# First-pass scores one step further ahead in two attentions, and fp32r scores over stacked parts in the latent attention

## The chip, the cores and the metric

The kernel is one launch on one core of a Trainium2 chip. The metric is device time in microseconds (us) from the first to the last instruction of an execution; lower is better.

## The reference, cut to what matters

Eight layers run one after the other on x, four batches of 512 tokens of 256 channels. The change touches the first and the seventh; the others (two-of-eight expert layers, two linear attentions, two expert-choice layers) stay as they are.

```python
# layer 1, full attention: 16 heads of 16
q, k, v = heads(x @ Wq.T), heads(x @ Wk.T), heads(x @ Wv.T)
out = softmax(q k^T / 4) v ;  x = x + merge(out) @ Wo.T
# layer 7, causal attention over a 64-wide latent
absorbed_k = (W_q @ W_uk).reshape(16, 16, 64)
c_kv = layernorm(x @ Wd_kv.T) * gamma + beta
scores = einsum(einsum(heads(x), absorbed_k), c_kv) / 4, masked to keys <= query
out = (softmax(scores) (c_kv @ W_uv.T)) @ W_o.T ;  x = x + out
```

x stands layer-normed before each. All is float32.

## The kernel before, in words

Both attentions run batch by batch (`it`, 0 to 3), in each batch over four groups of four heads (`hg`), and in each group over four key tiles of 128 (`kt`). One step (hg, kt) has two kinds of scores.

- First-pass scores (`scores`, L864 and L1252) have queries on partitions and find each query's maximum: `maximum` on DVE reads the bank. They are made one group ahead: while group hg is attended to, those of group `after` = hg + 1 run, one query tile a step, four heads a tile. The latent attention's causal tile of query tile qi is (qi + 1) x 128 wide; it takes the tiles in the order 3, 2, 1, 0, so a step is 512, 384, 256, then 128 wide, as its second-pass scores are.
- Second-pass scores (`scores_t`, L978 and L1364) have keys on partitions, with the maximum already subtracted, because it was added to the queries as an extra row. ACT takes the exponential (L1099, L1480), in the latent attention POOL clears the masked triangle (`affine_select`, L1178) and only then may `values` (L987, L1375) multiply by v.

When all 16 maxima of a group are there, `negate_max` (DVE) puts their negative into slots, `turn_max` (four PE transposes, L891, L1277) turns them, and `put_max` (DVE, L897, L1283) adds them to the group's queries. Before, these three come after step kt = 3, and on PE's queue the end of a group reads: `qk` (the projections of a later group's queries and keys), `turn_max`, `values` of tile 3, and a wait for `put_max`; then the next group begins.

The precision differs. The full attention keeps queries and keys as rounded fp32r parts stacked in 32 rows of a head (`qa`, `qb`, `ka`, `kb`), so that one score is two fp32r matmuls. Its `keep_qk` is four ACT operations (L1238 to L1241) that free the two banks of `qk`; `mask_qk` two more (L1244, L1245) after the exponentials of kt = 0; `split_qk` two on POOL (L1249, L1250) after those. The latent attention has plain fp32: one fp32 matmul a score (two instructions in the trace), `keep_qk` of two ACT operations (L860, L861), no mask and no split.

Engines take their queues in order. PE's banks: ring A has four (second-pass scores, `qk`, v), ring D three (first-pass scores, transposes, denominators, latent), ring O one (output of `values`). A bank is filled again only when its reader has released it. `beside` puts smaller work in certain steps: denominators of group hg - 1 at kt = 1, reciprocals at kt = 2. The next batch's layer norm is seven DVE steps in group 0 (two a step); its transposes stand at (1, 0), its latent projection at (1, 1), the latent's layer norm on DVE from (1, 1) to (2, 1) (`LATENT_AT`), the latent's transposes at (2, 2), where PE waits for their copy (L2824). A first block before the loop does group 0's first pass alone. After group 3 PE makes denominators (L1007), the output projection (L1023) and the next batch's v (L2833), in the rows and windows below called the tail.

Of the kernel before, what the change touches and what calls it, by code (L numbers as in the profile page):

```python
# [29 lines left out]
P = 128  # L30
# [790 lines left out]
LATENT_AT = {(1, 1): (0, 1), (1, 2): (1, 2), (1, 3): (2, 4), (2, 0): (4, 6), (2, 1): (6, 9)}  # L821


def causal_attention(nc, c, loads, w):
# [5 lines left out]
    qs = sb("qs", [P, HG, T])  # L830
    ks = sb("ks", [P, HG, T])
    mx = sb("mx", [P, NT, HJ])
# [11 lines left out]
    ones_row = c.small[:, c.at["ones_row"]:c.at["ones_row"] + 1]  # L844
# [4 lines left out]
    tiles = range(NT)[::-1]  # L849
    y_banks = c.banks[2:4]  # L850
    turn_at = (1, 0)
# [6 lines left out]
    def keep_qk(act, it, hg):  # L858
# [12 lines left out]
    def maximum(dve, it, hg, qi, j):  # L871
# [7 lines left out]
            mx[:, qi, j:j + 1])  # L879
        ins.then_inc(D.free.s, 1)  # L880

    def negate_max(dve, it, hg):
        dve.wait_ge(D.free.s, D.released(it, "max", hg, tiles[-1], MAX_ORDER[-1]))
        nc.vector.tensor_scalar(slots[:, :, :, 0], mx, -1.0, None, ALU.mult).then_inc(c.max_ready.s, 1)
# [9 lines left out]
    def put_max(dve, it, hg):  # L894
        dve.wait_ge(D.full.s, D.may_read(it))
        bank = D.read("turn", hg)
        nc.vector.tensor_tensor(qs[:, hg, :], qs[:, hg, :], bank[:], ALU.add).then_inc(D.free.s, 1)  # L897

    A.open(4)
    D.open(w.first_uses + max_uses, whole=False)  # L900
    c.first_step.open(w.first_links)
    c.max_ready.open(1)
    c.kt_ready.open(1)
    with nc.Block() as block:
        @block.tensor
        def _(pe):
# [8 lines left out]
            pe.wait_ge(A.free.s, A.released(0, "k", 0))  # L915
# [4 lines left out]
            pe.wait_ge(A.free.s, A.released(0, "k", 1))  # L920
            pe.wait_ge(D.free.s, D.released(0, "turn", 0))

        @block.scalar
        def _(act):
            act.wait_ge(c.s_small.s, 16)
            keep_qk(act, 0, 0)
            keep_qk(act, 0, 1)

        @block.vector
        def _(dve):  # L930
# [9 lines left out]
            negate_max(dve, 0, 0)  # L940
            put_max(dve, 0, 0)

        @block.gpsimd
        def _(pool):
# [4 lines left out]
            nc.gpsimd.memset(v[:, :, :, 0:1], 1.0).then_inc(c.set_up.s, 1)  # L949

# [3 lines left out]
    for k in (A, D, c.first_step, c.max_ready):  # L954
        k.close(1)
# [9 lines left out]
    c.max_ready.open(HG)  # L965
    c.os_ready.open(HG)
# [3 lines left out]
    c.ve.open(LN_LINKS + w.links)  # L970
    with nc.Block() as block:
        @block.tensor
        def _(pe):
            for it in turns(fills=(A, D, O)):
# [4 lines left out]
                def scores_t(hg, kt, pair):  # L979
                    q0 = kt * P  # L980
                    pe.wait_ge(A.free.s, A.may_fill(it, 2))
                    for j in (2 * pair, 2 * pair + 1):
                        bank = A.fill("s", hg, kt, j)
                        mm = nc.tensor.matmul(bank[:, q0:T], ks[head_rows[j], hg, kt * P:(kt + 1) * P],  # L984
                                              qs[head_rows[j], hg, q0:T], start=True, stop=True)
# [43 lines left out]
                def beside(hg, kt):  # L1029
# [16 lines left out]
                for hg in range(HG):  # L1046
                    after = (hg + 1) % HG
                    for kt in range(NT):
                        scores_t(hg, kt, 0)
                        if hg and kt == 0:  # L1050
                            pe.wait_ge(A.free.s, A.released(it, "k", after))
                        scores(pe, it, after, tiles[kt], MAX_ORDER[0])
                        scores(pe, it, after, tiles[kt], MAX_ORDER[1])
# [4 lines left out]
                        scores(pe, it, after, tiles[kt], MAX_ORDER[2])  # L1058
                        scores_t(hg, kt, 1)
                        scores(pe, it, after, tiles[kt], MAX_ORDER[3])  # L1060
                        beside(hg, kt)
                    if hg == 2:
                        pe.wait_ge(c.xt_moved.s, c.xt_moved.at(it, 1))
                    qk(pe, it, (hg + 2) % HG)
# [2100 lines left out]
```

## Time and profile before

| | us |
|---|---|
| median of 3 runs (2749.47 to 2757.79) | 2753.08 |
| the profiled execution | 2759.75 |
| its span | 2757.7 |
| PE busy in the span | 2385.3 (86%) |
| DVE busy | 1443.3 (52%) |
| ACT busy | 797.7 (29%) |
| POOL busy | 741.2 (27%) |

Times in the trace are from the span's start. The full attention's loop lies at 52.5 to 408 us, the latent attention's at 2331 to 2676 us. PE is the matmul engine, PEld its weight loads; a PE row's time is modelled and includes the drain, so the distance of two starts says what a pass takes.

### The profile page before, as it was taken

How to read it: one execution, taken by the hardware profiler on the slowest of the kernel's cores; microseconds unless marked ns; L12 is line 12 of the kernel's file. 1: busy time of each engine (PE TensorE's matmuls, PEld its weight loads, DVE VectorE, ACT ScalarE, POOL GpSimd, SP SyncE). 2: the span in 40 equal slices, each digit the busy share in tenths (PEclk: the TensorE clock that was granted, in tenths of full speed). 3: DMA queues.
4: the chain of work that ended last, by engine and by line, in shares of the span. 5: the costliest groups of instructions: out<-in, count | busy, mean ns of one | idle time of the engine just before them, and what ended most of it. 6: DMA issues, size and time to landing. Idle time of an engine off the chain costs nothing. (4 is left out here: it accounts for less than half of the span.)

```text
span 2757.7 us, 38736 instructions
## 1 busy us (share of the span) xinstructions
PE 2385.3 (86%) x13872; PEld 1667.5 (60%) x13872; DVE 1443.3 (52%) x4329; ACT 797.7 (29%) x1375; POOL 741.2 (27%) x927
## 2 busy tenths in 40 slices
PE   6999983968999999759489999999999766999985
PEld 3445443754656566547377888888888643545553
DVE  4576655337464747443454333333344565566566
ACT  3565552430101111234222222222232011333330
POOL 1111115224453545343211222222221100222220
PEclk9999995998999999869789999999999786999997
DMA  4940005231000000143300000000000000000000
GB/s 161 332 124 1 1 24 191 84 106 77 1 1 0 1 1 1 62 167 89 128 28 16 15 2 16 16 1 16 16 1 1 1 27 0 1 1 1 1 1 31
DMA packets 70473, 120.30 MB, mean 44 GB/s; under 512 B 4688, under 2 KB 61520, under 8 KB 68240
## 3 DMA queue, kind: packets, MB, share of 16 engines
q1 hardware_dynamic: 63472, 99.15, 11.3%
q0 software_dynamic: 6816, 18.69, 1.8%
q8 instruction: 116, 1.90, 0.3%
q14 instruction: 69, 0.57, 0.1%
HBM read 61.38 MB, written 56.44 MB: 43 GB/s over the span
## 5 line engine op out<-in xcount | busy, mean ns | idle before, releaser
L2072 PE MATMUL banks<-lin_parts 128*128 128x512 f32 x1152 | 306.5, 412 | 19.3 <-DVE lin_parts L2328 15.8
L2263 DVE TENSOR_TENSOR lin_rows<-banks,back 128x512 f32<-128x512 f32 x128 | 88.6, 692 | 390.8 <-PE banks L2085 390.7
L2072 PEld LDWEIGHTS banks<-lin_parts 128*128 128x128 f32 x1152 | 212.4, 193 | 76.0 <-issue 31.6
L1263 DVE TENSOR_REDUCE back<-banks 128x1 f32<-128x512 f32 x272 | 172.5, 685 | 80.2 <-PE banks L1257 78.5
L2393 POOL TENSOR_TENSOR lin_rows<-lin_rows,back 128x256 f32<-128x256 f32 x112 | 82.5, 736 | 454.8 <-ACT back L2226 453.3
L1866 POOL TENSOR_TENSOR lin<-lin 128x512 f32<-128x512 f32 x80 | 101.5, 1269 | 240.3 <-DVE lin L1803 240.3
L868 PE MATMUL banks<-back 32*128 32x128 f32 (+3 forms) x544 | 153.7, 497 | 13.3 <-DVE back L877 13.1
L1679 PE MATMUL banks<-xt,back 128*128 128x512 f32 x320 | 149.2, 610 | 9.9 <-PEq L417 9.9
L1480 ACT ACTIVATE back<-banks 128x1024 f32<-128x1024 f32 x128 | 128.8, 1033 | 66.5 <-PE banks L1372 66.5
L1780 ACT ACTIVATE lin<-banks 128x512 f32<-128x512 f32 x64 | 38.2, 597 | 344.0 <-PE banks L1728 205.8
L488 PE MATMUL banks<-moe_weights,moe_parts 128*128 x468 | 130.4, 415 | 0.5 <-DVE moe_parts L738 0.4
L877 DVE CUSTOM_DVE_ANT_0 back<-banks,back 128x384 f32<-128x384 f32 (+3 forms) x272 | 129.4, 481 | 0.0
L1099 ACT ACTIVATE back<-banks 128x1024 f32<-128x1024 f32 (+3 forms) x128 | 88.9, 703 | 132.7 <-PE banks L984 132.7
L618 POOL DMA_INDIRECT results<-moe x78 | 74.8, 959 | 186.5 <-ACT moe L591 186.5
L1741 PE MATMUL banks<-lin_late,lin 128*128 128x256 f32 x512 | 117.3, 382 | 8.0 <-DVE x L1832 5.2
L984 PE MATMUL banks<-back 32*128 32x128 f32 (+3 forms) x512 | 114.8, 485 | 8.5 <-DVE back L897 4.9
L2226 ACT ACTIVATE back<-banks 128x256 f32<-128x256 f32 x112 | 43.0, 384 | 267.6 <-PE banks L2120 267.6
L2135 PE MATMUL banks<-lin_late,lin_rows 128*128 128x256 f32 x512 | 118.8, 386 | 0.0
L868 PEld LDWEIGHTS banks<-back 32*128 32x128 f32 x544 | 69.2, 195 | 80.6 <-DVE back L877 57.1
L1741 PEld LDWEIGHTS banks<-lin_late,lin 128*128 128x128 f32 x512 | 96.1, 190 | 32.9 <-DVE x L1832 10.1
L1679 PEld LDWEIGHTS banks<-xt,back 128*128 128x128 f32 x320 | 61.5, 198 | 79.8 <-issue 78.7
L1256 PE MATMUL banks<-qk_parts 32*128 32x512 f32 x272 | 104.5, 503 | 5.5 <-DVE back L1263 5.1
(318 smaller groups left out, 5244.8 us busy)
## 6 DMA issues: line engine op xcount, KB each, us to landing
sorted_rows<-empty_tile SPq DMA_DIRECT2D x16, 2064.0 KB, 19.6
moe<-ffn SPq DMA_DIRECT2D x16, 768.0 KB, 5.3
moe<-sorted_rows SPq DMA_DIRECT2D x78, 129.0 KB, 2.1
moe<-results SPq DMA_DIRECT2D x16, 512.0 KB, 4.9
back<-p_raw SPq DMA_DIRECT2D x8, 1024.0 KB, 5.2
lin_late<-p_late SPq DMA_DIRECT2D x2, 2048.0 KB, 9.3
back<-p SPq DMA_DIRECT2D x1, 3600.0 KB, 16.4
back<-p SPq DMA_DIRECT2D x2, 1792.0 KB, 8.3
```

The source lines that it names most:

```text
L488: mm = nc.tensor.matmul(bank[:], xp[:, j % X_SLOTS, a, kd * P:(kd + 1) * P], split[:, bass.ds(w + (b * UNIT + kd * 2 * F2), 2 * F2)], star ...
L868: nc.tensor.matmul(bank[:, 0:n], qs[head_rows[j], hg, qi * P:(qi + 1) * P], ks[head_rows[j], hg, 0:n], start=True, stop=True).then_inc(D.f ...
L877: ins = nc.vector.tensor_tensor_reduce(w.scratch[:, turn, 0:n], bank[:, 0:n], w.mask[:, T - n:T], 1.0, -3e38, ALU.add, ALU.max, mx[:, qi, ...
L984: mm = nc.tensor.matmul(bank[:, q0:T], ks[head_rows[j], hg, kt * P:(kt + 1) * P], qs[head_rows[j], hg, q0:T], start=True, stop=True)
L1256: nc.tensor.matmul(bank[:], qa[head_rows[j], hg, mine], ka[head_rows[j], hg, :], start=True, stop=False)
L1263: nc.vector.tensor_reduce(mx[:, qi, j:j + 1], bank[:], AX, ALU.max).then_inc(D.free.s, 1)
L1480: nc.scalar.activation(pt[:, (kt % 2) * 2 + pair, :, :], two[:, :, :], ACT.Exp, scale=0.25).then_inc(A.free.s, 2)
L1679: mm = nc.tensor.matmul(bank[:], w[:, kd, :], c.xt[:, kd, :], start=(kd == 0), stop=(kd == KD - 1))
L1741: mm = nc.tensor.matmul(bank[:, (i % 2) * DM:(i % 2 + 1) * DM], ot[:, h, i * P:(i + 1) * P], wo[:, g * HQ + h, :], start=(h == 0), stop=(h ...
L1866: nc.gpsimd.tensor_tensor(dst, rot[:, r % 2, 0, :], rot[:, r % 2, 1, :], ALU.add)\
L2072: mm = nc.tensor.matmul(bank[:], wp[:, a, m, kd, r * P:(r + 1) * P], xp[:, b, x, kd, :], start=((a, x, kd) == (0, 0, 0)), stop=((a, x, kd) ...
L2135: mm = nc.tensor.matmul(bank[:, (i % 2) * DM:(i % 2 + 1) * DM], gt[:, w % 2, r, i * P:(i + 1) * P], wo[:, 2 * u + r, :], start=(r == 0), s ...
```

## The change

In both attentions first-pass scores run one step further ahead: step (hg, kt) does the next tile, and step (hg, 3) does the first tile of group hg + 2. `negate_max` moves to the end of kt = 2, `turn_max` to the end of kt = 3, ahead of `qk` on PE's queue, and `put_max` behind the maxima of kt = 3. The maxima get two buffers. The first block makes four scores more.

In the latent attention queries and keys become stacked fp32r parts, with the helpers of the full attention: `keep_qk` of four ACT operations, `mask_qk` and `split_qk`. POOL's split stands behind the masks of kt = 0. `qk` is made three groups ahead, so the next batch's norm, transposes and latent are moved up, and x^T is copied by ACT at (1, 0). The widest tile stays first (tile order 0, 3, 2, 1, shifted by one).

```diff
-LATENT_AT = {(1, 1): (0, 1), (1, 2): (1, 2), (1, 3): (2, 4), (2, 0): (4, 6), (2, 1): (6, 9)}
+LATENT_AT = {(1, 0): (0, 2), (1, 1): (2, 5), (1, 2): (5, 9)}
 # causal_attention
-    tiles = range(NT)[::-1]
+    tiles = (0, 3, 2, 1)
-    turn_at = (1, 0)
+    turn_at = (0, 3)
-        nc.scalar.activation(qs[:, hg, :], A.read("q", hg)[:], ACT.Identity)
-        nc.scalar.activation(ks[:, hg, :], A.read("k", hg)[:], ACT.Identity, bias=ones_row)\
-            .then_inc(A.free.s, 2)
+        nc.scalar.activation(signed[:], q[:], ACT.Identity, scale=plus_minus)
+        nc.scalar.activation(q_low[:], q[:], ACT.Identity, scale=lower)
+        nc.scalar.activation(ka[:, hg, :], key[:], ACT.Identity)
+        nc.scalar.activation(k_up[:], key[:], ACT.Identity, bias=ones_rows, scale=upper).then_inc(A.free.s, 2)
+    def mask_qk(act, it, hg):
+        nc.scalar.activation(qb[:, hg, :], signed.bitcast(F32), ACT.Identity, scale=upper)
+        nc.scalar.activation(k_hi[:], ka[:, hg, :].bitcast(F32), ACT.Identity, scale=upper).then_inc(c.qk_masked.s, 1)
+    def split_qk(pool, it, hg, k):
+        pool.wait_ge(c.qk_masked.s, c.qk_masked.at(it, k))
+        nc.gpsimd.tensor_tensor(qa[:, hg, :], q_low[:], signed.bitcast(F32), ALU.add)
+        nc.gpsimd.tensor_tensor(kb[:, hg, :], k_up[:], k_hi[:], ALU.subtract).then_inc(c.qk_parts.s, 1)
     # scores (scores_t alike)
-        nc.tensor.matmul(bank[:, 0:n], qs[head_rows[j], hg, qi * P:(qi + 1) * P], ks[head_rows[j], hg, 0:n],
-                         start=True, stop=True).then_inc(D.full.s, 1)
+        nc.tensor.matmul(bank[:, 0:n], qa[head_rows[j], hg, mine], ka[head_rows[j], hg, 0:n], start=True, stop=False)
+        nc.tensor.matmul(bank[:, 0:n], qb[head_rows[j], hg, mine], kb[head_rows[j], hg, 0:n],
+                         start=False, stop=True).then_inc(D.full.s, 1)
     # first block, PE (full_attention alike)
             turn_max(pe, 0, 0, 1)
+            pe.wait_ge(c.qk_parts.s, c.qk_parts.at(0, 2))
+            for j in MAX_ORDER:
+                scores(pe, 0, 1, tiles[0], j)
     # loop, PE (full_attention alike, without the last lines on the latent)
+                        group, tile = (hg + 1 + (kt + 1) // NT) % HG, tiles[(kt + 1) % NT]
-                        scores(pe, it, after, tiles[kt], MAX_ORDER[0])
+                        scores(pe, it, group, tile, MAX_ORDER[0])
                         beside(hg, kt)
+                        if kt == NT - 1:
+                            turn_max(pe, it, after, hg + 1)
-                    qk(pe, it, (hg + 2) % HG)
-                    turn_max(pe, it, after, hg + 1)
+                    qk(pe, it, (hg + 3) % HG)
                     values(hg, NT - 1)
-                    if (hg, kt) == (1, 1):
+                    if (hg, kt) == (1, 0):
                         w.project_latent(pe, it)
-                    if (hg, kt) == (2, 2):
+                    if (hg, kt) == (1, NT - 1):
                         w.turn_latent(pe, it)
     # loop, ACT
+                        if kt == 0:
+                            mask_qk(act, it, (hg + 2) % HG)
-                        if (hg, kt) == (2, 0):
+                        if (hg, kt) == (1, 0):
                             nc.scalar.activation(flat(c.xt[:]), flat(w.next_xt[:]), ACT.Identity)
     # loop, DVE (full_attention alike, its norm steps stay two a step)
                         beside(hg, kt)
+                        if kt == NT - 2:
+                            negate_max(dve, it, after, c.ve)
+                        if kt == NT - 1:
+                            put_max(dve, it, after)
-                        for step in norm[:2]:
+                        for step in norm[:3 if kt == 0 else 2]:
                             norm.pop(0)()
-                    negate_max(dve, it, after)
-                    put_max(dve, it, after)
     # loop, POOL
                         ins.then_inc(c.sum_ready.s, 1)
+                        if kt == 0:
+                            split_qk(pool, it, (hg + 2) % HG, hg + 1)
```

## Rows read from the trace of the kernel before

**Rows 1.** Windows: length, busy us (instructions) by engine, PE clock, DMA; both loops.

```profile
52.50:408.00 355.50, 336.53 (x2135) 173.01 (x2134) 221.73 (x473) 196.90 (x254) 56.38 (x48) 0.98 0.34 102
2331.00:2676.00 345.00, 316.50 (x2121) 175.02 (x2120) 212.62 (x1072) 124.45 (x193) 86.07 (x272) 0.93 0.00 1
```

**Rows 2.** Timeline, start and us: end of a group in the full attention.

```profile
177.13 0.17 DVE L1267 TENSOR_SCALAR qk_parts<-back 128x16 fp32r<-128x16 f32 x1
...
179.26 0.60 PE L1277 MATMUL banks<-small_pack,back 128*128 128x128 f32 x4
...
179.79 1.06 PE L1383 MATMUL banks<-back 128*32 128x512 f32 x8
...
180.78 0.51 PE L1370 MATMUL banks<-qk_parts 32*128 32x512 f32 x2
...
181.12 0.39 PE L1372 MATMUL banks<-qk_parts 32*128 32x512 f32 x1
...
181.81 0.61 ACT L1488 ACTIVATE back<-banks 128x512 f32<-128x512 f32 x1
...
182.29 1.97 ACT L1480 ACTIVATE back<-banks 128x1024 f32<-128x1024 f32 x2
...
183.39 0.50 PE L1370 MATMUL banks<-qk_parts 32*128 32x512 f32 x2 [0.31 <-ACT back L1480]
...
185.55 1.27 POOL L1249 TENSOR_TENSOR qk_parts<-back,qk_parts 128x512 fp32r<-128x512 f32 x1 [14.69 <-DVE back L1263]
```

**Rows 3.** Waits of the full attention's denominators (line L1394): us, times.

```profile
  ACT back L1488: 16.6, 8
```

**Rows 4.** Timeline: first block of the full attention.

```profile
25.98 0.69 ACT L1238 ACTIVATE qk_parts<-banks,small_pack 128x512 fp32r<-128x512 f32 x1
...
32.39 0.51 PE L1256 MATMUL banks<-qk_parts 32*128 32x512 f32 x3 [0.23 <-POOL qk_parts L1250]
...
33.26 10.28 DVE L1263 TENSOR_REDUCE back<-banks 128x1 f32<-128x512 f32 x16 [17.60 <-PE banks L1257]
```

**Rows 5.** Timeline: first block of the latent attention.

```profile
2312.35 0.60 ACT L860 ACTIVATE back<-banks 128x512 f32<-128x512 f32 x1 [60.00 <-PE banks L2830]
...
2314.95 1.13 PE L868 MATMUL banks<-back 32*128 32x512 f32 x6
```

**Rows 6.** Windows: batch 1 of the latent attention, groups 0 to 3 and the tail.

```profile
2418.01:2431.25 13.24, 11.99 (x89) 5.94 (x88) 11.55 (x67) 5.99 (x10) 4.22 (x16) 1.00 0.00 1
2431.25:2450.30 19.05, 18.15 (x141) 9.84 (x141) 13.53 (x70) 7.24 (x11) 5.26 (x18) 1.00 0.01 3
2450.30:2471.42 21.12, 18.45 (x121) 9.34 (x120) 14.63 (x71) 7.77 (x11) 5.12 (x16) 0.83 0.00 0
2471.42:2488.15 16.73, 16.30 (x120) 8.41 (x116) 9.63 (x52) 7.25 (x11) 5.33 (x17) 0.90 0.00 1
2488.15:2503.28 15.13, 13.39 (x72) 10.09 (x68) 3.83 (x12) 3.17 (x7) 1.58 (x3) 1.00 0.00 1
```

**Rows 7.** Timeline of that batch: group 0's end, then group 3 and its end.

```profile
2431.64 1.38 DVE L218 TENSOR_SCALAR xn<-x,mv,rstd 128x256 f32<-128x256 f32 x4
...
2476.22 0.70 PE L984 MATMUL banks<-back 32*128 32x512 f32 x2 [0.43 <-DVE back L897]
...
2476.75 0.59 PE L984 MATMUL banks<-back 32*128 32x512 f32 x2
...
2479.53 0.19 POOL L1176 TENSOR_TENSOR pool_spare<-small_pack 128x1 f32<-128x1 f32 x1 [0.43 <-ACT back L1099]
2479.67 0.41 POOL L1178 TENSOR_SCALAR_AFFINE_SELECT back<-back 128x256 f32<-128x256 f32 x1
...
2484.24 0.85 PE L996 MATMUL banks<-back 128*32 128x384 f32 x8
...
2489.97 0.60 PE L891 MATMUL banks<-small_pack,back 128*128 128x128 f32 x4
...
2491.89 1.06 PE L1007 MATMUL banks<-small_pack,back 128*128 128x4 f32 x8 [0.96 <-ACT back L1108]
```

More of the change, by code:

```diff
@@ L896, in put_max @@
         bank = D.read("turn", hg)
[L897 to L901, printed above, removed]
+        nc.vector.tensor_tensor(qb[:, hg, :], qb[:, hg, :].bitcast(F32), bank[:], ALU.add).then_inc(D.free.s, 1)
+    A.open(6, whole=False)
+    D.open(w.first_uses + max_uses + HJ, whole=False)
+    c.first_step.open(w.first_links + 1)
     c.max_ready.open(1)
+    c.qk_masked.open(2)
+    c.qk_parts.open(2)
     c.kt_ready.open(1)
@@ L925, in _ @@
             act.wait_ge(c.s_small.s, 16)
-            keep_qk(act, 0, 0)
-            keep_qk(act, 0, 1)
+            for hg in range(2):
+                keep_qk(act, 0, hg, hg)
+                act.wait_ge(A.free.s, A.released(0, "k", hg))
+                mask_qk(act, 0, hg)
+            keep_qk(act, 0, 2, 2)
         @block.vector
@@ L939, in _ @@
                     maximum(dve, 0, 0, qi, j)
-            negate_max(dve, 0, 0)
+            negate_max(dve, 0, 0, c.first_step)
             put_max(dve, 0, 0)
+            for j in MAX_ORDER:
+                maximum(dve, 0, 1, tiles[0], j)
         @block.gpsimd
@@ L1048, in _ @@
                     for kt in range(NT):
+                        group, tile = (hg + 1 + (kt + 1) // NT) % HG, tiles[(kt + 1) % NT]
                         scores_t(hg, kt, 0)
-                        if hg and kt == 0:
-                            pe.wait_ge(A.free.s, A.released(it, "k", after))
-                        scores(pe, it, after, tiles[kt], MAX_ORDER[0])
-                        scores(pe, it, after, tiles[kt], MAX_ORDER[1])
+                        if kt == NT - 1:
+                            pe.wait_ge(c.qk_parts.s, c.qk_parts.at(it, hg + 1))
+                        scores(pe, it, group, tile, MAX_ORDER[0])
+                        scores(pe, it, group, tile, MAX_ORDER[1])
                         if (hg, kt) == (0, 1):
@@ L1305, in _ @@
             turn_max(pe, 0, 0, 1)
+            pe.wait_ge(c.qk_parts.s, c.qk_parts.at(0, 2))
+            for j in MAX_ORDER:
+                scores(pe, 0, 1, 0, j)
             pe.wait_ge(A.free.s, A.released(0, "k", 2))
-            pe.wait_ge(D.free.s, D.released(0, "turn", 0))
+            pe.wait_ge(D.free.s, D.released(0, "max", 1, 0, MAX_ORDER[-1]))
         @block.scalar
@@ L1327, in _ @@
             put_max(dve, 0, 0)
+            for j in MAX_ORDER:
+                maximum(dve, 0, 1, 0, j)
         @block.gpsimd
@@ L1441, in _ @@
                             values(hg, kt - 1)
-                        scores(pe, it, after, kt, MAX_ORDER[2])
+                        scores(pe, it, *ahead, MAX_ORDER[2])
                         scores_t(hg, kt, 1)
-                        scores(pe, it, after, kt, MAX_ORDER[3])
+                        scores(pe, it, *ahead, MAX_ORDER[3])
                         beside(hg, kt)
+                        if kt == NT - 1:
+                            turn_max(pe, it, after, hg + 1)
                     qk(pe, it, (hg + 3) % HG)
-                    turn_max(pe, it, after, hg + 1)
                     values(hg, NT - 1)
```

115 lines of the change are left out of this document (74 added, 41 removed).

## The prediction, made before the changed kernel was run

> **What bounds the kernel now.** I read the windows of the two loops first, then the waits line by line, then the timeline of a group's end in each loop, last the first blocks.
>
> In the windows the reader is to see that no engine is full in either loop: in the latent attention PE is busy 316.5 of 345 us, DVE 212.6, ACT 124.5, POOL 86.1, and PE's busy time holds drains and matmuls running side by side [rows 1]. So order and waits set the time, and I look for what ends last at a group's end.
>
> In the full attention (the timeline) `qk` ends at 179.26, PE turns the maxima until 179.79 and does `values`, and the next group's scores start at 180.78 and end about 181.5 (0.51 and 0.39, started 0.34 apart). Their exponential starts only at 182.29: ACT is still moving `qk`'s banks (its copy of O starts at 181.81). PE's next scores, at 183.39, wait for that exponential [rows 2]. So ACT, counted from `qk`'s end, ends the boundary: 182.29 - 179.26 = 3.03 us. `turn_max` (0.53) and `put_max` lie beside it. After group 3 the denominators wait for ACT too, 16.6 us in 8 waits [rows 3].
>
> In the latent attention `qk` takes 1.82 us at full clock (the window border 2488.15 to 2489.97), and the next group's scores do wait for `put_max` (0.43 before 2476.22) [rows 6, 7]. That wait is what the change takes away; at 12 such ends it is 5 us.
>
> **The change part by part.** The sum is made against the profiled execution, 2759.75 us, which is 6.67 us above the median 2753.08; I put the difference on the median.
>
> *A. The full attention's loop.* No work is removed; three things move. `turn_max` now stands ahead of `qk` on PE, so `qk`, ACT's chain and the exponential that PE waits for all come 0.53 us later, at 12 group ends and, through the denominators, 4 tails: 16 x 0.53 = 8.5 us [rows 2, 3]. What `put_max` no longer delays is nothing, since ACT is late there anyway. `negate_max` (three operations of 0.17, 0.5 with their waits) moves from a place beside `qk` to between the maxima of kt = 2 and 3 [rows 2]. In groups 1 to 3 I cost it at nothing, as PE is at `values` then; if that cover is gone it costs 0.5 each, 6 us. In group 0 DVE also carries the norm, and there it delays the last maxima: 4 x 0.5 = 2 us. A = 10.5 (8.5 to 16.5).
>
> *B. Its first block* makes four maxima more, 10.28 / 16 = 0.64 each [rows 4]: 2.6 us.
>
> *C. The latent first block* gets the split: in the full attention the first scores start 32.39 - 25.98 = 6.4 us after ACT's first operation, in the latent one 2314.95 - 2312.35 = 2.6 [rows 4, 5]: +3.8. Four maxima of 128 columns come on top; no more than B's 2.6 and no less than nothing, I take 1.1 as they are a quarter as wide. C = 4.9 (3.8 to 6.4).
>
> *D. The latent loop.* What it gains on PE: a 512-wide score pair takes 0.53 + 0.59 = 1.12 us from start to end in fp32 [rows 7], 0.34 + 0.39 = 0.73 as stacked fp32r [rows 2]. That is 0.39 each time PE gets to scores, twice a step. Narrower fp32r pairs of this kind are not in the trace; between 0 and 0.39, I scale with the width: 0.3, 0.2, 0.1. So up to 2.0 us a group (0.8 to 3.1). I now go through batch 1, whose windows are cut at the first scores and at each `qk` [rows 6], at full clock, counting the new cuts at `turn_max`.
>
> - Group 0 is DVE's (busy 11.55 of 13.24). Scores are ready 0.4 earlier, but ahead of the maxima of kt = 3 now stand the norm's last step, which lay beside `qk` (1.38), and `negate_max` (0.5); then the eight transposes of xn, two times 0.53, ahead of `turn_max`. 13.24 - 0.4 + 1.9 + 1.0 = 15.7 [rows 2, 6, 7].
> - Groups 2 and 3 have no norm and no latent left. From the cut: `turn_max` 0.53 and `qk` 1.82 make 2.35. By the full attention POOL's split starts 185.55 - 179.26 = 6.29 after `qk`'s end, since ACT does two exponentials and the mask first, and takes 2 x 1.27 [rows 2]; only then come POOL's two masks of kt = 1, 0.19 + 0.41 each [rows 7]. `values` of kt = 1 is free at 2.35 + 6.29 + 2.54 + 1.2 = 12.4, more than a microsecond after PE could be there. From it to the next `qk` were 2488.15 - 2484.24 = 3.9 [rows 7], less 0.2: 16.1. Before: 21.12 and 16.73, the first with the latent's end in it.
> - Group 1 gets all of the latent. DVE's busy time in groups 1 and 2 over twice group 3's is 13.53 + 14.63 - 2 x 9.63 = 8.9; 1.3 of it (two bank copies of about B's 0.64) goes to group 0. 9.6 + 7.6 = 17.2 of DVE work [rows 6], which starts after `turn_max`, `qk`, `values` (some 0.5) and the first pair, 3.6; with 0.4 for the hand-over of the latent's transposes, 21.2. Before: 19.05.
> - The tail starts 0.53 later, and ACT has the longer `keep_qk`: from `qk`'s end to the denominators were 1.92 [rows 7], in the full attention 182.42 - 179.26 = 3.16 [rows 2]. 15.13 + 0.53 + 1.24 = 16.9.
>
> Sum 86.0, against 85.3 before. What PE gains is eaten by ACT's four more operations, POOL's split and the DVE work that no longer lies beside `qk`. But the sum has full clock throughout, and batch 1 had not: the granted clock was 0.83 and 0.90 of 2.4 GHz in groups 2 and 3, so 7 and 3 us at 1.2 GHz. A `qk` there takes 1.8 more. With two such in a batch it is 89.6. PE waits no less after the change, so I take three quarters of that, 88.7. The mean batch before was 345 / 4 = 86.25 [rows 1]. D = 4 x 2.45 = 9.8 (-1 to 21: full clock throughout; half clock as before and a microsecond more in groups 2 and 3).
>
> A + B + C + D = 10.5 + 2.6 + 4.9 + 9.8 = 27.8; 2753.08 + 27.8 = 2781 us. Ends: 8.5 + 2.6 + 3.8 - 1 = 14 and 16.5 + 2.6 + 6.4 + 21 = 46; both highest at once is unlikely, so the forecast's own range is 2767 to 2796.
>
> **The rivals.**
>
> *PE carries the latent attention.* If the three engines' extra work lies beside PE, as PE's 316.5 of 345 suggests, 16 groups save 2.0 each, 32 us; and if the 0.53 in the full attention goes into some other wait, only B and C stand against it: -32 + 7.5 = -24.5, 2729 us. For it: DVE is the releaser of PE's first-pass scores, and it is fed earlier. Against it: ACT is what PE waits for after `qk` already in the full attention, and POOL's split was never ahead of a masked triangle there. It decides from the point where `values` of kt = 1 doesn't wait for POOL.
>
> *It cancels.* The turned maxima hide in the full attention (A = 0), the latent loop comes out at full clock (D = -1): 2.6 + 4.9 - 1 = +6.5, 2760 us. Against it: PE starts `qk` right behind the last scores, with no wait to hide in.
>
> *The clock falls more often.* PE was at half clock in some of the latent attention's stalls, 0.93 over the loop against 0.98 in the full attention, where it waits less [rows 1]. If the new stalls at `values` and at `qk`'s banks bring it down at all four `qk` of a batch instead of two, that is 2 x 1.8 x 4 = 14 us over the sum with two (31), 2798 us. The Trainium skill ("TensorE: Matmul & The Clock Gate", section "Why this matters for your kernels") says that idle gaps between bursts of matmuls bring the clock back to half; the trace's lower clock in the loop with more waiting agrees with that. It speaks against a change that makes matmuls shorter and leaves the waits.
>
> **How the numbers follow.** Forecast 0.50, PE carries 0.20, it cancels 0.15, the clock 0.15. I call a difference within 0.3% (8.3 us) no change, about what a measurement of this kernel can tell. Faster: 0.20, from the first rival. Same: 0.15. Slower: 0.65. The range reaches over the second and third rival, 2745 to 2804, and leaves out most of the first.
>
> **What would show it.** Right: in the full attention the exponential of kt = 0 still starts about 3.0 us after `qk`'s end, `turn_max` stands between the last scores and `qk`, and the loop is some 10 us longer than 355.5. In the latent loop POOL's first operation of kt = 1 starts after the split, `values` of kt = 1 waits for POOL, group 0 and group 1 are longer, group 2 shorter. Wrong: PE is at `values` of kt = 1 after POOL is done, or the latent loop is well below 340 us; then PE's passes were the bound. If the full attention's loop is not longer, the step that fails is A.

## The result, and the profile after

The changed kernel takes 2862.56 us (median of 4 runs, 2858.10 to 2868.45); beside it the kernel before took 2754.67 on the same chip. The ratio is 1.0395, with a 95% interval of 1.0369 to 1.0421. Forecast was 2781 us, range 2745 to 2804: the sign was right, the size not. The profiled execution took 2860.68 us, 100.9 over that of before.

Windows of after over both loops (length, busy us with instructions by engine, the column before the last two is PE's granted clock), for [rows 1]:

```profile
55.68:425.56 369.88, 338.61 (x2120) 170.74 (x2116) 219.25 (x472) 196.02 (x252) 56.46 (x48) 0.95 0.35 98
2357.72:2777.35 419.63, 347.96 (x2112) 205.24 (x2106) 228.46 (x1104) 159.63 (x256) 125.97 (x304) 0.70 0.00 1
```

The full attention's loop is 17 us longer, the latent one 76, and there the clock fell from 0.93 to 0.70. The clock has two levels, so a stretch's time at 1.2 GHz is 2 x (1 - clock) x its length: 48 us of the latent loop before, 252 after. I call these half-clock us. To compare kernels I cut each loop at the same events, in these rows and from here on: from the first exponential's start to the end of the last addition to x. So cut, the loops before were 353.23 and 343.41 us:

```profile
53.36:406.59 353.23, 335.08 (x2120) 171.60 (x2115) 221.65 (x472) 195.73 (x252) 56.38 (x48) 0.98 0.34 102
2332.50:2675.91 343.41, 315.00 (x2112) 174.31 (x2106) 212.59 (x1072) 124.05 (x192) 86.07 (x272) 0.93 0.00 1
```

What half clock does to single matmuls, in the latent loop's groups of instructions (line, engine, operation, shape, count, busy us, mean ns of one), first after, `values` 512 and 384 wide:

```profile
L1041 PE MATMUL banks<-back 128*32 128x512 f32 x128 | 25.8, 887 | 6.1 <-POOL back L1231 6.1
L1041 PE MATMUL banks<-back 128*32 128x384 f32 x128 | 22.2, 782 | 0.0
```

and before:

```profile
L996 PE MATMUL banks<-back 128*32 128x512 f32 x128 | 17.1, 605 | 0.0
L996 PE MATMUL banks<-back 128*32 128x384 f32 x128 | 14.3, 520 | 0.0
```

The same instructions, not touched by the change, take 1.5 times as long. Not all do: those 256 wide take 1.3 times (589 ns against 452), and those 128 wide, right behind `qk`, 293 ns in both kernels. PE's busy time grew from 315.00 to 347.96 us although its scores became shorter.

Group 2 of batch 1 shows how it comes about (timeline: start, us, engine, line; in brackets the idle time before and its releaser):

```profile
2507.89 0.69 ACT L872 ACTIVATE qk_parts<-banks,small_pack 128x512 fp32r<-128x512 f32 x1 [7.98 <-PE banks L2895]
...
2509.52 0.79 ACT L875 ACTIVATE back<-banks,small_pack 128x512 f32<-128x512 f32 x1
2510.18 0.62 ACT L1158 ACTIVATE back<-banks 128x512 f32<-128x512 f32 x1
...
2510.36 0.50 PE L1027 MATMUL banks<-qk_parts 32*128 32x512 f32 x2 [1.10 <-ACT back L875]
2510.66 1.97 ACT L1146 ACTIVATE back<-banks 128x1024 f32<-128x1024 f32 x2
...
2511.76 0.69 PE L1027 MATMUL banks<-qk_parts 32*128 32x384 f32 x2 [0.51 <-ACT back L1146]
...
2513.40 1.94 PE L1041 MATMUL banks<-back 128*32 128x512 f32 x8 [0.61 <-POOL back L1231]
...
2516.38 0.20 POOL L1229 TENSOR_TENSOR pool_spare<-small_pack 128x1 f32<-128x1 f32 x1
...
2517.45 0.41 POOL L1231 TENSOR_SCALAR_AFFINE_SELECT back<-back 128x256 f32<-128x256 f32 x1
...
2518.76 1.51 PE L1041 MATMUL banks<-back 128*32 128x384 f32 x8
...
2524.26 1.11 PE L918 MATMUL banks<-small_pack,back 128*128 128x128 f32 x4
```

PE waits 1.10 us for ACT's fourth operation on `qk`'s banks, 0.51 for the exponential, 0.61 for the masks. The clock was 0.50 already from 2500 to 2506 us, in the end of group 1, where PE had waited 2.16 and 1.64 us for maxima; it was 0.96 from 2508.08 to 2511, and 0.50 again from 2511 to 2524. So behind the wait of 1.10 us PE runs slowly once more: `turn_max`'s four transposes take 1.11 us where they took 0.60 at the end of a group before [rows 7]. The group's clock:

```profile
2508.08:2528.68 20.60, 18.38 (x121) 9.29 (x117) 10.13 (x54) 9.43 (x16) 7.86 (x19) 0.59 0.00 1
```

Waits of PE in the latent loop (us in total, times, longest), before:

```profile
PE banks L868 <- DVE back L877: 12.1, 20, 1.3
PE banks L984 <- DVE back L897: 4.9, 12, 0.4
PE banks L1007 <- ACT back L1108: 3.8, 4, 1.0
```

and after:

```profile
PE banks L891 <- DVE back L901: 28.8, 21, 2.9
PE banks L1027 <- ACT back L875: 12.9, 12, 1.1
PE banks L1052 <- ACT back L1158: 10.8, 4, 2.7
PE banks L1041 <- POOL back L1231: 6.8, 12, 1.0
PE banks L1027 <- ACT back L1146: 4.6, 8, 0.7
```

The wait for `put_max` (L984 on L897, 4.9 us) is gone, as the change has it. In its place PE waits longer for first-pass banks and for O's copy ahead of the denominators, and newly for `qk`'s banks, the masks and an exponential.

The end of a group in the full attention after, for [rows 2]:

```profile
185.26 0.66 PE L1332 MATMUL banks<-small_pack,back 128*128 128x128 f32 x4
...
187.47 1.88 PE L1643 MATMUL banks<-xt,back 128*128 128x512 f32 x4
...
189.45 0.69 ACT L1293 ACTIVATE qk_parts<-banks,small_pack 128x512 fp32r<-128x512 f32 x1 [2.96 <-PE banks L1643]
...
192.22 1.97 ACT L1542 ACTIVATE back<-banks 128x1024 f32<-128x1024 f32 x2
```

`turn_max` (L1332) now stands ahead of `qk`, and ACT's chain begins when `qk` ends.

### The profile page after: what moved, and what is told of

Read it like the earlier page. It is cut to its first block and busy times, and to the rows that moved or that the text cites. A ratio compares the mean times of both kernels' runs of the same rounds, so it can differ in the third digit from the quotient of the medians.

```text
span 2858.7 us, 38946 instructions
## 1 busy us (share of the span) xinstructions
PE 2427.6 (85%) x13892; PEld 1704.5 (60%) x13892; DVE 1460.3 (51%) x4379; ACT 841.5 (29%) x1451; POOL 784.2 (27%) x963
## 5 line engine op out<-in xcount | busy, mean ns | idle before, releaser
L901 DVE CUSTOM_DVE_ANT_0 back<-banks,back 128x128 f32<-128x128 f32 (+3 forms) x276 | 130.5, 477 | 0.0
L1146 ACT ACTIVATE back<-banks 128x1024 f32<-128x1024 f32 (+3 forms) x128 | 88.6, 712 | 123.8 <-PE banks L1029 123.8
L891 PE MATMUL banks<-qk_parts 32*128 32x128 f32 (+3 forms) x276 | 97.7, 511 | 32.1 <-DVE back L901 29.3
L2200 PEld LDWEIGHTS banks<-lin_late,lin_rows 128*128 128x128 f32 x512 | 99.1, 194 | 15.2 <-issue 0.3
L157 DVE COPY spare<-small_pack 128x1 f32<-128x1 f32 x321 | 48.3, 151 | 112.8 <-PE banks L892 111.0
## 6 DMA issues: line engine op xcount, KB each, us to landing
back<-p SPq DMA_DIRECT2D x1, 3600.0 KB, 16.7
```

Source lines behind the costliest of these rows:

```text
L891: nc.tensor.matmul(bank[:, 0:n], qa[head_rows[j], hg, mine], ka[head_rows[j], hg, 0:n], start=True, stop=False)
L901: ins = nc.vector.tensor_tensor_reduce(w.scratch[:, turn, 0:n], bank[:, 0:n], w.mask[:, T - n:T], 1.0, -3e38, ALU.add, ALU.max, mx[:, hg % ...
L1146: nc.scalar.activation(pt[:, (kt % 2) * 2 + pair, :, q0:T], two[:, :, q0:T], ACT.Exp, scale=0.25).then_inc(A.free.s, 2)
L2200: mm = nc.tensor.matmul(bank[:, (i % 2) * DM:(i % 2 + 1) * DM], gt[:, w % 2, r, i * P:(i + 1) * P], wo[:, 2 * u + r, :], start=(r == 0), s ...
```

## The experiments

My theory after the result: short fp32r passes leave PE too little to do, its clock halves, and everything on PE becomes slower ("clock"). Its rival: ACT's longer chain, POOL's split and the packed latent take the time, and half clock is only their sign ("waits").

**Which attention.** `latent_only` has the full attention of before:

```diff
-full_attention of after
+full_attention of before
```

> The latent attention as after the change, the full attention as before it. If the two parts add up, it takes what the changed kernel takes less the 19 us that its first block and loop of the full attention grew by in the traces (2.3 + 16.7): about 2843 us. Both theories (clock, waits) expect that; under 2820 or over 2860 would say that the parts disturb each other. It is the base for the next kernels.

2847.81 us, ratio 1.0325 [1.0296, 1.0353]. The other half, with the latent attention of before, and the same with one move:

```diff
 # full_turn_behind, in full_attention of after
-    if kt == NT - 1:
-        turn_max(pe, it, after, hg + 1)
 qk(pe, it, (hg + 3) % HG)
+turn_max(pe, it, after, hg + 1)
```

> Full attention as after, latent attention as before: terms A and B alone. The prediction's sum gives 13.1 us over before, 2772 us; by the stages of the profile of after (16.7 + 2.3) it is 2778 us.

> As the full attention alone, with turn_max put back behind qk; the maxima stay one step further ahead. If the 0.53 us of turn_max ahead of qk is the price, at 16 places: 8.5 us faster than the full attention alone, about 2769 us. Rival (the longer loop is half clock and maxima one step ahead, wherever turn_max stands): within 3 us of the full attention alone.

`full_only` took 2776.66 us against 2758.81, 17.9 over, ratio 1.0060 [1.0047, 1.0073]; with `turn_max` behind `qk` again 2763.13, ratio 1.0013 [1.0000, 1.0026]. By these medians 13.5 of the 17.9 us are `turn_max` ahead of `qk`, and 4.3 are left for the maxima's step ahead. The loops of the two profiled executions split it otherwise, 7.7 us and 9.4 (that of `full_turn_behind` was 4.9 us above its median):

```profile
55.45:425.77 370.32, 340.19 (x2120) 169.85 (x2116) 219.20 (x472) 196.75 (x252) 56.63 (x48) 0.94 0.33 97
56.71:419.34 362.63, 342.27 (x2120) 175.13 (x2116) 220.52 (x472) 195.92 (x252) 56.44 (x48) 0.96 0.33 99
```

So `turn_max`'s place costs something like 8 to 13 us. The two halves add up: 88.6 us over before for `latent_only` and 17.9 for `full_only` make 106.4 of the 107.9 of the whole change.

**The latent change taken apart.** It has three parts: the order (maxima a step further ahead, packed latent), the operations that make the parts, and short passes. Each of these kernels has some of them; the full attention is always that of before. `before_stream` and `ahead_stream` leave out the lower parts, so their scores are rounded and not the reference's.

```diff
 # ahead_fp32: order alone          # parts_only: parts and fp32r, order of before
 # before_stream: fp32r alone, two matmuls of the same rounded operands
-nc.tensor.matmul(bank[:, 0:n], qs[..], ks[..], start=True, stop=True)
+nc.tensor.matmul(bank[:, 0:n], qs[..], ks[..], start=True, stop=False)
+nc.tensor.matmul(bank[:, 0:n], qs[..], ks[..], start=False, stop=True)
 # ahead_stream: that in the order of after
 # after_waits: order and parts of after, one fp32 matmul a score
-nc.tensor.matmul(bank[:, 0:n], qa[..], ka[..], start=True, stop=False)
-nc.tensor.matmul(bank[:, 0:n], qb[..], kb[..], start=False, stop=True)
+nc.tensor.matmul(bank[:, 0:n], qa[..].bitcast(F32), ka[..].bitcast(F32), start=True, stop=True)
```

> In the latent attention only the order of the change: first-pass scores one step ahead, the norm and the latent moved up, qk three groups ahead, but plain fp32 scores, two ACT operations a group, no mask, no split. Full attention as before. Theory clock (the shorter fp32r passes leave TensorE too little to do, its clock halves, and all that it does takes longer): the clock stays over 0.88 in the latent loop and the time is 2745 to 2770 us. Theory waits (latent packed into group 1, norm into group 0, transposes ahead of qk): most of the 76 us of the latent loop is there with fp32 too, 2790 us or more.

> In the latent attention the stacked fp32r parts with their ACT and POOL work, and qk three groups ahead with the norm and the latent moved up, but first-pass scores, negate, turn and put in the order of before. Full attention as before. Theory clock: clock about 0.7 in the latent loop, as slow as with the whole change within 15 us, 2825 to 2860 us. Theory waits: 2780 to 2815 us, as the moved transposes and maxima are gone.

> Before's latent attention in its order, with its operations on ACT, POOL and DVE, but q and k held as fp32r and each score as two fp32r matmuls of the same operands (the sum is twice the score in one rounded pass, halved where the maximum is negated; the exponentials are not the reference's). Before's waits, after's streaming. Clock theory: granted clock in the latent loop below 0.80, loop 370 to 410 us, time 2785 to 2825 us. Waits theory: nothing is added to any engine and score pairs are up to 0.39 us shorter, so the loop loses up to 2.0 us a group: 2727 to 2759 us.

> Full attention as before. Latent attention in after's order (maxima one step further ahead, packed latent) with after's streaming: q and k held as fp32r, each score as two fp32r matmuls of the same operands (twice the rounded score, halved where the maximum is negated; the exponentials are not the reference's); but none of the operations that make the parts: ACT copies two banks a group as before, no masks, no split on POOL. Theory both (short passes cost only where the parts' operations on ACT and POOL make PE wait): the loop is the 354 us of the order alone less the 17 that short passes gained in before's order, about 337, clock above 0.82, time 2745 to 2770 us. Rival (the order and short passes alone bring the clock down): loop above 380 us, clock below 0.75, time 2795 us or more.

> Full attention as before, latent attention in the order of after with all its operations on ACT, POOL and DVE, but each score as one matmul of the first parts in fp32; the second part of each score is left out, so the scores are not the reference's. All the waits of after, about the streaming of before. Clock theory (fp32r passes leave PE too idle, and everything on PE then runs at half clock): the latent loop falls back to 350 to 375 us from the 424 of the latent attention alone, its granted clock is above 0.84, time 2770 to 2795 us. Waits theory (POOL's split, ACT's longer chain and the packed latent take the time): 2830 to 2850 us, as the latent attention alone (2848).

| kernel | order | parts | fp32r | time, us | ratio | latent loop, us | clock | half-clock us |
|---|---|---|---|---|---|---|---|---|
| before | | | | | | 343.4 | 0.93 | 48 |
| before_stream | | | x | 2744.39 | 0.9950 [0.9933, 0.9967] | 325.9 | 0.88 | 78 |
| ahead_fp32 | x | | | 2772.63 | 1.0045 [1.0028, 1.0063] | 354.2 | 0.88 | 85 |
| ahead_stream | x | | x | 2775.96 | 1.0066 [1.0049, 1.0083] | 366.0 | 0.76 | 176 |
| after_waits | x | x | | 2815.05 | 1.0207 [1.0190, 1.0224] | 391.2 | 0.86 | 110 |
| parts_only | | x | x | 2822.62 | 1.0229 [1.0208, 1.0251] | 406.4 | 0.72 | 228 |
| latent_only | x | x | x | 2847.81 | 1.0325 [1.0296, 1.0353] | 424.3 | 0.69 | 263 |

The clocks have two digits, so the half-clock us are good to some 4. The windows of the latent loop that decide, of `before_stream`:

```profile
2327.74:2653.67 325.93, 289.46 (x2112) 176.07 (x2108) 214.00 (x1072) 122.99 (x192) 86.58 (x272) 0.88 0.00 1
```

of `after_waits`:

```profile
2337.99:2729.14 391.15, 334.06 (x2112) 183.02 (x2106) 225.21 (x1104) 159.76 (x256) 125.53 (x304) 0.86 0.00 1
```

of `latent_only`:

```profile
2344.27:2768.60 424.33, 350.95 (x2112) 207.29 (x2109) 229.44 (x1104) 159.72 (x256) 126.22 (x304) 0.69 0.00 1
```

Both theories missed: `before_stream` came where the waits theory had it, the four others between the marks of the two. Short passes by themselves do not ruin the clock: in before's order they make the loop 17.5 us shorter, at 0.88. But waits by themselves are not the whole either: `after_waits` has all of after's operations and loses 48 us, `latent_only` 81. The same exchange of fp32 for fp32r is worth -17.5 us with before's waits, +11.8 with the new order's, +33.2 with all of after's. That is the order of PE's waits with fp32 scores (27.5, 31.9 and 55.4 us in the loop), but 4.4 us more of them can't by their sum turn a gain of 17.5 into a loss of 11.8. Between those two the longest wait for a first-pass bank went from 1.3 to 2.3 us; which waits matter was not tried.

One sum holds all seven loops. Take a loop without half clock, an amount for each part, and a price for each half-clock us; least squares give 322.9 us for the bare loop, +1.4 for the order, +24.6 for the parts' operations, -26.4 for the short passes, and 0.38 us for each half-clock us. It misses none of the seven by more than 2.6 us. It is a fit of five numbers to seven loops of one profiled execution each, so its small terms are not to be trusted to a microsecond.

**The price of half clock, from one kernel alone.** Runs of the same kernel differ in the clock that they are granted. Among 23 runs of the kernel before on one chip, spans and clocks go together (correlation 0.88): 2748.4 us at 0.917, which is 456 half-clock us, and 2762.6 at 0.911, 492; the slope over all 23 is 0.37. Wherever there are twelve or more runs of one kernel it lies between 0.30 and 0.42. The work is the same in all of them, so the price does not rest on the fit alone. It is a slope through scatter: half-clock us on spans, the other way round, gives 0.35 to 0.54 for the same sets. The traces show it too: thirteen of these kernels have before's full attention unchanged, and that loop took from 352.27 us at 0.98 (`before_fill`) to 363.59 at 0.94 (`parts_spread`), 0.34 us for each half-clock us. So a loop can differ by 11 us without any edit to it.

**More streaming, no other work.** `double_pass` makes each score's first pass of `latent_only` twice; `latent_fill` adds 48 matmuls of zeros to it; `before_fill` adds 16 to the kernel before, where PE is idle.

```diff
 # double_pass
-nc.tensor.matmul(bank[:, 0:n], qa[..], ka[..], start=True, stop=False)
+for again in (True, False):
+    nc.tensor.matmul(bank[:, 0:n], qa[..], ka[..], start=True, stop=again)
 # latent_fill, at the end of steps kt = 1, 2, 3
+nc.tensor.matmul(O.banks[0][:], zeros[:], ka[:, hg, :].bitcast(F32), start=False, stop=False)
 # before_fill, at (2, 2): two of these ahead of the last first-pass score, two at the end
+nc.tensor.matmul(O.banks[0][:], zeros[:], ks[:, 2, :], start=False, stop=False)
```

> The latent attention as after the change, but each score's first fp32r matmul is made twice (the first of the two is overwritten): the same waits and the same work on ACT, DVE and POOL, more streaming on TensorE. Full attention as before. At one clock 128 sets of scores take 0.07 to 0.23 us longer, some 19 us. Theory clock: the clock rises over 0.8 in the latent loop and the kernel is faster than the one without the doubling, by 20 to 50 us, in spite of the added work. Theory waits: slower than without by about 19 us, clock about as before (0.70).

> Full attention as before, latent attention as after, and 48 matmuls more: at the end of steps kt = 1, 2 and 3 of each group PE multiplies a tile of zeros (128x128) with 512 columns in fp32 and adds the result, nothing, to O's bank. Only streaming is added, no wait and no work on another engine; at full clock one takes about 0.5 us (a 128x512 projection in fp32 is two of 1.0 us for two), 24 us in all. Theory clock: PE is no longer idle where it waits, the loop's granted clock rises from 0.69 to 0.80 or more, and the time falls by 15 us or more from 2848, to 2833 or less. Rival (half clock is only a symptom of waits that stay as long): 2848 to 2872 us.

> The kernel before with 16 matmuls more: in the latent attention, group 2, kt = 2, where PE is idle 1.3 and 0.9 us behind DVE's latent steps and the clock then falls, two such zero matmuls ahead of the last first-pass score and two at the step's end. Theory clock: groups 2 and 3 no longer run at half clock (7 and 3 us of each batch), at 0.4 us lost for each microsecond of half clock 4 us a batch: 2740 to 2750 us. Rival: no change or up to 8 us slower.

`double_pass` took 2831.32 us, 16.5 under `latent_only` with 512 matmuls more in its loop, which is 403.3 us at 0.79 (169 half-clock us, 94 fewer):

```profile
2339.10:2742.37 403.27, 340.27 (x2620) 216.54 (x2614) 226.97 (x1104) 160.01 (x256) 125.51 (x304) 0.79 0.00 1
```

By the price those 94 are 36 us; the loop is 21 shorter, so the added passes cost some 15. The gain is a little under the 20 that the clock theory asked for, but with nothing else changed, more streaming made the kernel faster: half clock is not only a sign of the waits. `latent_fill` took 2855.77, 8.0 over it: its windows row is

```profile
2348.84:2782.39 433.55, 362.88 (x2208) 193.10 (x2202) 227.16 (x1104) 159.99 (x256) 127.16 (x304) 0.79 0.00 1
```

The clock rose nearly as expected, and the time did not fall: by its marks this is the rival's result. My explanation afterwards: 81 half-clock us fewer are worth 31 by the fit, but the 48 fillings take 70.5 us of PE, 1.47 each, not the 0.5 that I had: a row's x2 of a 128x512 projection is the two instructions of one fp32 matmul, not two matmuls. And where PE has work to do after the wait, a filling delays it. `before_fill` raises the clock of the kernel before:

```profile
2333.22:2671.14 337.92, 314.42 (x2144) 173.62 (x2138) 212.64 (x1072) 123.79 (x192) 86.07 (x272) 0.98 0.00 1
```

Half clock went from 48 to 14 us, which by the price is 13, and the loop is 5.5 us shorter than before's; the fillings may have cost the rest. But before's latent loop, unchanged, took 338.9 to 344.5 us at 0.92 to 0.94 in five kernels, so the higher clock is clear of that scatter and the shorter loop is not. In the whole time nothing is to be seen: 2755.74 us, ratio 1.0004 [0.9990, 1.0018], the rival's mark.

**Which operations open the gaps.** `no_split` leaves all of ACT's operations and cuts POOL's split to 8 columns; `late_split` moves the split behind the masks of kt = 1; `parts_spread` has the parts and fp32r in before's order of maxima, but ACT only copies q and k at the group's end, and makes the parts from the copies later.

```diff
 # parts_spread, against parts_only
 def keep_qk(act, it, hg):
-    nc.scalar.activation(signed[:], q[:], ACT.Identity, scale=plus_minus)
-    ... three more from PSUM
+    nc.scalar.activation(raw_q[:], A.read("q", hg)[:], ACT.Identity)
+    nc.scalar.activation(raw_k[:], A.read("k", hg)[:], ACT.Identity).then_inc(A.free.s, 2)
 # the six others: two behind the exponentials of kt = 0, two of kt = 1, two of kt = 2
 # late_split, against latent_only
-if kt == 0:
+if kt == 1:
     split_qk(pool, it, (hg + 2) % HG, hg + 1)
```

> Full attention as before, latent attention as after with all of ACT's and DVE's operations, but POOL's split reduced to one operation of 8 columns; each score as two fp32r matmuls of the same upper parts (the lower parts of q and k are left out, so the scores are not the reference's). If POOL's split, in front of its masks of kt = 1 and of the first scores of the group after next, is what PE waits for: the loop falls from 424 to 360 us or less, time below 2785 us. Rival (ACT's six operations where before had two, ahead of the exponentials PE waits for): loop 400 us or more, time 2825 us or more.

> Full attention as before, latent attention as after, POOL's split moved from ahead of its masks of kt = 1 to behind them. The prediction had values of kt = 1 wait for this split. If it does: 1 us or more at 16 groups, and less half clock, at least 15 us under the latent attention alone (2848), 2833 us or less. If values of kt = 1 comes later than the masks anyway, as the timeline of after shows in batch 1: within 8 us of 2848.

> Full attention as before; latent attention with stacked fp32r parts in before's order of maxima (qk one group further ahead), but at a group's end ACT only copies q and k (two operations, as before); the six operations that make the parts read those copies and stand behind the exponentials of kt = 0, 1 and 2, two each, POOL's split behind its masks of kt = 2. Theory (ACT's six operations in two places, at the group's end and between kt = 0 and 1, open the gaps that let the clock fall): the loop comes from the 406 of the same order with the chain at the group's end towards the 326 of short passes without parts: 330 to 350, time 2745 to 2768 us. Rival (any added work on ACT and POOL costs as much, wherever it stands): loop 390 or more, 2805 us or more.

`no_split`: 2828.14 us, ratio 1.0262 [1.0245, 1.0279], loop 408.7 at 0.71; the split on POOL is worth some 16 us of loop. The 42.7 us that are left over `ahead_stream`, which has the same order and short passes, belong to ACT's operations and the few on DVE that go with them: the rival's result, and the larger share. `late_split`: 2853.26, 5 over `latent_only`, within the 8 of its second mark; `values` of kt = 1 did not wait for POOL. `parts_spread`: 2778.49, ratio 1.0078 [1.0062, 1.0094], 44 us under `parts_only`:

```profile
2348.09:2705.23 357.14, 300.65 (x2112) 183.21 (x2108) 238.01 (x1104) 177.59 (x288) 127.33 (x304) 0.83 0.00 1
```

It has more ACT work than `parts_only` (177.59 us, against 159.69) and a loop shorter by 49.3. So it is not the amount of work that PE pays for, but where it stands: four operations between `qk` and the exponentials, with PE's banks held meanwhile, and two behind the first exponentials. POOL's split moved with them; `late_split` says that this alone gains nothing. The loop still misses my 330 to 350, in an execution 10 us above the median.

**Kernels meant to beat both.** Four runs. `o_late` moves before's copy of O, in both attentions, behind the next group's first exponential. `max_one_pass` drops the second matmul of each first-pass score of the full attention, since a maximum that is slightly off only shifts the softmax. `max_pass_but_one` keeps it in group 0's steps, where PE waits for DVE anyway; `max_pass_and_fill` adds to that one zero matmul at each place of `before_fill`.

```diff
 # max_one_pass
-nc.tensor.matmul(bank[:], qa[..], ka[..], start=True, stop=False)
-nc.tensor.matmul(bank[:], qb[..], kb[..], start=False, stop=True).then_inc(D.full.s, 1)
+nc.tensor.matmul(bank[:], qa[..], ka[..], start=True, stop=True).then_inc(D.full.s, 1)
```

> The kernel before, with one move in both attentions: ACT's copy of O at a group's end (groups 0 to 2) goes behind the first exponential of the next group. If ACT, counted from the end of qk, ends the boundary in both loops, that exponential starts 0.48 us earlier at 24 places: 11 us faster, 2748 us; if only in the full attention, 6 us faster, 2753. Rival (values of kt = 0 waits for O's bank, which now comes free later): no faster, or up to 0.5 us slower at 24 places, 2771.

> The kernel before; in the full attention each first-pass score, which serves only the maximum, is one fp32r matmul (upper and lower part of q against the rounded k) instead of two; the exponential's scores keep both, so the softmax only shifts by a hair. 1024 matmuls of 512 columns of PE's 335 us busy in that loop go. If PE carries the loop and its clock stays at 0.98: 15 to 35 us faster, 2722 to 2742 us. Rival (DVE's maxima and ACT's exponentials end the steps, and shorter passes bring PE's clock down as in the latent attention): no faster, or up to 20 us slower.

> As the kernel with one pass for the maxima of the full attention, but the first-pass scores of group 1, which stand in group 0's steps beside the norm, keep their second matmul: there PE waited for DVE (0.28 and 0.95 us in one step) and fell to half clock with one pass. If the clock in that loop comes back from 0.94 to 0.97 or more and groups 1 to 3 keep their 0.9 to 1.2 us each: 12 us under the kernel before, 2744 us. Rival (the clock falls elsewhere, or DVE and ACT end the steps): 2750 to 2756 us.

> The same, and in the latent attention, group 2, kt = 2, one zero matmul at each of the two places instead of two (one takes about 0.95 us at full clock, PE is idle 1.3 and 0.9 us there). If the clock stays up as with two at each place (0.98) and the fillings now hide in the idle time: 8 us under the kernel without them. If one at each place is too little: the same time as without.

None beats the kernel before: ratios 1.0015 [1.0005, 1.0025], 0.9990 [0.9975, 1.0004], 0.9993 [0.9972, 1.0013] and 0.9996 [0.9982, 1.0010]. In `o_late` the exponential of kt = 0 does come 0.47 us sooner after the first of kt = 3 (8.43 us instead of 8.90), and the next step is 0.48 longer (3.51 instead of 3.03), as O's copy now stands in it. In `max_one_pass` 256 matmuls go, not the 1024 that I had (the trace has 254 fewer), so 15 to 35 us were too many from the start. PE's busy time in the loop falls from 335.08 to 320.94 us, the clock from 0.98 to 0.94, and the loop from 353.2 to 346.5. With group 1's second matmuls kept the loop is 350.1 at 0.95, short of the 0.97 that I wanted. With the smaller fillings the latent loop's clock is 0.95, and the kernel takes 2757.08 us instead of 2753.60: no gain.

## Why the prediction was wrong

By its own steps, with loops of the profiled executions:

- **B and C** held: the first block of the full attention came 2.3 us later (2.6 predicted), from the latent projection to the first exponential it is 4.0 us more (4.9). One execution tells this to some 2 us: in the kernels with before's full attention its first exponential starts at 51.5 to 53.7 us.
- **A** had the right mechanism and was too small: `turn_max` stands between the last scores and `qk`, and from `qk`'s end at 189.35 to the exponential at 192.22 are 2.87 us, predicted about 3.0. But 10.5 us were predicted, and the loop is 16.7 longer. `turn_max`'s place, put at 8.5, is 13.5 by the medians and 7.7 by the profiled loops. Half clock is 37 us of the loop in after (0.95) and 44 in `full_only` (0.94) instead of 14 (0.98), which at 0.38 is 9 to 12 us; A had no clock term. How much of that is A's doing stays open, as before's own loop was found at 0.94 to 0.99. `o_late` shows a reading of it as too simple, too: it is not the first exponential that ends the boundary, but all that ACT does until step kt = 1.
- **D** is the step that failed: 9.8 predicted, 76.2 measured. The mis-sized term in it is the clock. The sum gave a batch 86.0 us at full clock and 2.7 for the clock, against 86.25 before. The runs show 252 half-clock us in the loop, at 0.38 some 96 us or 24 a batch, where before's loop held 48, some 5 a batch. The part at full clock missed the other way: by the fit a batch without half clock is 80.7 us before (322.9 / 4) and, with 1.4 + 24.6 - 26.4 for the change, 80.6 after. So 86.0 was some 5 us a batch too long, which hid 20 us of the miss by luck.
- The reason within that term: "PE waits no less after the change, so I take three quarters of that". PE waits 2.5 times as long (the rows above, with two of 3.1 in after and of 3.1 and 3.6 in before: 27.5 to 70.1 us), and what follows a wait runs slowly as a whole, `values`, denominators, transposes and scores. `qk`, which I had priced alone at 1.8 a piece, hardly changed: 48.8 us of PE in the loop before, 50.1 after.
- Of the marks: POOL's first operation of kt = 1 starts after the split (2516.38). `values` of kt = 1 does not wait for POOL: the masks are done at 2517.86, and it starts at 2518.76, behind PE's own slow work. In all 16 groups these, the 384 wide, wait 0.0 us in the rows above, and `late_split` says the same. That was a sign of being wrong that I had named, but PE was late at half clock, not for its passes at full clock. From exponential to exponential, in batch 1, groups 0 and 1 got longer as predicted (16.60 to 23.13 and 20.59 to 25.90 us); group 2 got shorter by 0.4 (21.02 to 20.60) where I had 5; and group 3 with the tail went from 27.07 to 33.0, in batches 0 and 2 to 35.9 and 36.2, where I had 1.1. The longer wait of the denominators for O's copy is as computed (3.8 to 10.8 us in 4, 1.75 each against 1.77); beside it the clock there fell from 1.00 to between 0.67 and 0.79.
- **The rivals.** "The clock falls more often" had the mechanism, but at 14 us over the sum against 78 for the 204 half-clock us that came on top, as it counted `qk` alone. "PE carries" was right on what short passes save (32 predicted, 26.4 by the fit; `before_stream` gained 17.5 with 30 more half-clock us); it fell because the parts' operations don't lie beside PE.

The rule of the Trainium skill ("TensorE: Matmul & The Clock Gate", section "Why this matters for your kernels") that gaps between bursts of matmuls bring half clock agrees with the traces: 0.70 after PE's waits grew. The same page of the Trainium skill (section "HAM oscillation — how this bites in real kernels") reckons the loss as half of the time at half clock; the runs here give 0.30 to 0.42. That part of PE's slower work lies where it would have waited anyway would explain the difference; it was not tried by itself, and the slopes the other way round, 0.35 to 0.54, reach up to a half.

What stays open: why `ahead_fp32` loses 10.8 us. By the fit its order costs 1.4 at full clock and the rest is half clock, but which of its waits starts it was not tried. And why the same code runs at 0.94 in one kernel and 0.98 in another, no run tells.

## What to carry to other kernels

When a change makes matmuls shorter or adds work ahead of what PE waits for, price the clock over every matmul behind the wait, not over the one next to it: read half-clock us of the stretch before, and ask what the change does to PE's waits. Ask the same of a faster pass: the same exchange gained 17.5 us where PE waited 27.5, and lost 33 where it waited 55.4. Added work on an idle engine is cheap behind what PE waits for and dear ahead of it: moving six operations, and POOL's split with them, gave back 49 of a 406 us loop with more work in it.

## What the runs showed of the hardware

In group 2 of after PE waited no longer than 1.10, 0.51 and 0.61 us at a time, and its clock was 0.59 over the 20.60 us; no wait in the whole loop, at 0.70, was longer than 2.9 us. I had looked for half clock only behind longer stalls. Matmuls of zeros raise the clock: 16 of them brought the latent loop of before to 0.98, where without them it was at 0.92 to 0.94 in five kernels. And code that no edit touched ran at another clock from kernel to kernel, the full attention's loop at 0.94 to 0.99 in thirteen, 11 us apart.
